# GNN layer with edge softmax: another order of the score steps, of the second softmax part and of the warming before the node steps

**Profiler page.** The page is one execution under the profiler, slowest core; times in us unless marked ns, Lnnn a source line. Parts: engine busy times, 40 slices in busy tenths (PEclk is TensorE's granted clock), DMA queues, the critical chain, the costliest instruction groups (busy, mean ns, idle before and its releaser), DMA issues.

```text
span 1674.4 us, 31273 instructions
## 1 busy us (share of the span) xinstructions
PE 1622.1 (97%) x10507; PEld 1452.2 (87%) x10507; DVE 1512.0 (90%) x4621; ACT 1290.6 (77%) x2370; POOL 1271.3 (76%) x1282
## 2 busy tenths in 40 slices
PE   7989999999979999999999999999999999999997
PEld 6878889877869898999999998989899999999897
DVE  4787899688649999999999999999999999999997
ACT  3676788322448888888888888888888888888884
POOL 7766663266768888888888888888888888888883
PEclk9999999999989999999999999999999999999999
DMA  5988994244357777777777777777777777777752
GB/s 177 340 300 291 329 335 168 58 153 145 122 98 173 178 175 177 175 173 175 172 177 171 178 167 182 171 178 175 176 176 176 173 171 179 170 178 168 178 128 70
DMA packets 95140, 303.79 MB, mean 181 GB/s; under 512 B 16222, under 2 KB 21694, under 8 KB 94980
## 3 DMA queue, kind: packets, MB, share of 16 engines
q0 software_dynamic: 42336, 138.54, 40.7%
q1 hardware_dynamic: 52644, 163.26, 27.9%
HBM read 134.48 MB, written 118.53 MB: 151 GB/s over the span
## 4 chain that ended last, share of the span: by engine, by line
PE 83%; DVE 9%; ACT 4%; issue 2%; DMA 1%; POOL 0%; SPq 0%; POOLq 0%; DVEq 0%; ACTq 0%
PE banks L896 33%; PE banks L885 33%; PE banks L871 5%; PE banks L849 4%; PE banks L364 3%; ACT a_hs L320 2%; PE banks L372 2%; ACT a_hd L320 1%; PE banks L386 1%; DVE a_stats L184 1%; DVE a_hts_lo L238 1%; PE banks L356 1%; DVE a_htd_lo L238 1%; DVE a_cols L229 1%; DVE c_total L919 1%
## 5 line engine op out<-in xcount | busy, mean ns | idle before, releaser
L896 PE MATMUL banks<-d_w_hi,d_act_hi 128*128 128x256 f32 x1564 | 454.1, 290 | 0.0
L896 PE MATMUL banks<-d_w_hi,d_act_lo 128*128 128x256 f32 x1564 | 436.7, 279 | 0.0
L896 PE MATMUL banks<-d_w_lo,d_act_hi 128*128 128x256 f32 x1564 | 436.0, 279 | 0.0
L1100 ACT ACTIVATE vt<-vt,d_zx_nmr,d_zx_rstd 128x256 f32<-128x256 f32 x391 | 223.1, 595 | 142.4 <-POOL d_zx_nmr L1215 142.4
L885 PE MATMUL banks<-d_zt_hi,d_w_hi 128*128 128x512 f32 (+1 forms) x784 | 310.8, 396 | 1.5 <-DVE d_zt_lo L993 1.4
L885 PE MATMUL banks<-d_zt_lo,d_w_hi 128*128 128x512 f32 (+1 forms) x784 | 310.7, 396 | 0.0
L885 PE MATMUL banks<-d_zt_hi,d_w_lo 128*128 128x512 f32 (+1 forms) x784 | 310.5, 396 | 0.0
L896 PEld LDWEIGHTS banks<-d_w_hi,d_act_lo 128*128 128x128 f32 x1564 | 294.6, 188 | 0.0
L896 PEld LDWEIGHTS banks<-d_w_hi,d_act_hi 128*128 128x128 f32 x1564 | 294.4, 188 | 0.0
L896 PEld LDWEIGHTS banks<-d_w_lo,d_act_hi 128*128 128x128 f32 x1564 | 294.0, 188 | 0.0
L1197 POOL TENSOR_TENSOR vt<-vt,d_g_row 128x1024 f32<-128x1024 f32 x98 | 287.9, 2938 | 3.5 <-ACT vt L1100 3.5
(11 more groups left out here) (175 smaller groups left out, 3641.1 us busy)
## 6 DMA issues: line engine op xcount, KB each, us to landing
agg_scratch<-vt SPq DMA_DIRECT2D x100, 512.0 KB
vt<-in_x SPq DMA_DIRECT2D x97, 512.0 KB, 4.3
vt<-agg_scratch POOLq DMA_DIRECT2D x97, 512.0 KB, 5.5
vt<-vt POOLq DMA_DIRECT2D x97, 512.0 KB, 7.4
out<-vt SPq DMA_DIRECT2D x97, 512.0 KB, 2.9
a_xd<-in_x,a_idx POOLq DMA_INDIRECT x98
a_xs<-in_x,a_idx POOLq DMA_INDIRECT x98
score_scratch<-a_score SPq DMA_DIRECT2D x98, 4.0 KB
```

The costliest lines, as they stand in the source:

```text
L896: ins = nc.tensor.matmul(Y[s % 2][:, j, :], a[:, c, j * P:(j + 1) * P], w[:, c, :], start=False, stop=(c == KF - 1 and w is w2_lo), skip_g ...
L1100: ins = nc.scalar.activation(zn[gz % 2][:, j, :], z[gz % ZR][:, j, :], ACT.Identity, bias=zx_nmr[:, at % NR, 0, j:j + 1], scale=zx_rstd[:, ...
```

**Timings so far.**

- median of 3 executions: 1675.93 us (1674.48 to 1676.59)
- profiled execution, own time: 1676.27 us
- its span in the trace: 1674.4 us
- TensorE matmul busy: 1622.1 us (97%)
- VectorE busy: 1512.0 us (90%)
- ScalarE busy: 1290.6 us (77%)
- GpSimd busy: 1271.3 us (76%)
- mean granted TensorE clock: 0.989
- chain that ended last, by engine: PE 83%, DVE 9%, ACT 4%, issue 2%

**Task.**

```python
h = relu(layernorm(x))
Q, K, V = h @ Wq, h @ Wk, h @ Wv
scores = einsum('ehd,ehd->eh', Q[dst], K[src]) * SCALE
w = softmax of scores over the edges of one dst      # exp(s - max), / (sum + 1e-8)
out = zeros.at[dst].add(V[src] * w) @ Wo_w + Wo_b
out = layernorm(h + out, ln1)
ffn = gelu(out @ ffn_w1 + ffn_b1) @ ffn_w2 + ffn_b2
return x + layernorm(out + ffn, ln2)
```

**Modification.**

- Score stage: AHEAD goes from 12 to 2, so that steps 2 to 11 also have the standard order. The steps -2 to 1 are written out, with small shifts on VectorE (in step -1 the statistics of a side come between two low parts) and on ScalarE (in steps 0 and 1 the second side is normalised in one piece).
- Softmax, second part: its first steps begin one message step earlier, its exponentials move from message step 4 to 3 and ahead of the copy of the rows; the four stores of its result each wait for their own part. In message step 10 the cast of the weights stands behind the copy of the rows.
- The matmuls that fill TensorE at the start of the message stage are now 128x128 on the identity.
- Node stage: 60 warming matmuls in place of 48, then a wait for the first rows of the aggregate, then 12 more. The second transpose of the first group goes to another bank, and no longer waits for the low part of the first.

```diff
@@ -110,7 +110,7 @@
         sem("a_std_done"), sem("a_guess_done"), sem("a_square_done"), sem("a_slope_done"))
     cols_done = sem("a_cols_done")
     WARM, IDLE = 88, 18
-    FIRST, AHEAD = -2, 12
+    FIRST, AHEAD = -2, 2
 
     def there(g):
         return 0 <= g < EG
@@ -239,19 +239,22 @@
                                             ALU.subtract).then_inc(lo_done[side], 1)
 
             for s in range(FIRST, EG):
-                if s < AHEAD:
+                if s == FIRST:
+                    statistics(0, (0, 1))
+                    inverse_root(0)
+                    statistics(1, (0,))
+                elif s == -1:
+                    low_part(0, 0)
+                    statistics(1, (1,))
+                    low_part(0, 1)
+                    inverse_root(1)
+                    statistics(2, (0,))
+                elif s < AHEAD:
                     products(s)
-                    if s >= 1:
-                        low_part(s + 1, 0)
-                        head_sums(s)
-                    else:
-                        head_sums(s)
-                        low_part(s + 1, 0)
-                    if s == -1:
-                        low_part(s + 1, 1)
-                    statistics(s + 2, (0, 1) if s == FIRST else (1,))
-                    if s >= 0:
-                        low_part(s + 1, 1)
+                    low_part(s + 1, 0)
+                    head_sums(s)
+                    statistics(s + 2, (1,))
+                    low_part(s + 1, 1)
                     inverse_root(s + 2)
                     statistics(s + 3, (0,))
                 else:
@@ -324,9 +327,12 @@
 
             for s in range(FIRST, EG):
                 key_copy(s, 0)
-                normalise(s + 1, 1, (2, 3))
+                if s == -1 or s >= AHEAD:
+                    normalise(s + 1, 1, (2, 3))
                 key_copy(s, 1)
                 high_part(s + 1, 0)
+                if 0 <= s < AHEAD:
+                    normalise(s + 1, 1, (0, 1, 2, 3))
                 if s >= AHEAD:
                     root(s + 2)
                 if s == 10:
@@ -343,7 +349,8 @@
                 if s == EG - 1:
                     messages.casts(act, 1)
                 normalise(s + 2, 0, (0, 1, 2, 3))
-                normalise(s + 2, 1, (0, 1))
+                if s == FIRST or s >= AHEAD - 1:
+                    normalise(s + 2, 1, (0, 1))
                 if s == softmax.EXP_DURING_SCORES:
                     softmax.scalar(act, 0)
 
@@ -374,7 +381,7 @@
                 return ins
 
             def transpose(g, side):
-                if side == 1 and g <= 1:
+                if side == 1 and g == 0:
                     warm(IDLE)
                 pe.wait_ge(h_done[side], g + 1)
                 if side == 1:
@@ -429,8 +436,8 @@
 
     DURING_SCORES = {12: (0,), 13: (1,), 14: (2,), 16: (3,), 17: (4,), 18: (5,), 19: (6,), 20: (7,), 21: (8,), 22: (9,)}
     EXP_DURING_SCORES = 15
-    DURING_MESSAGES = {2: (0,), 3: (1,), 4: (2,), 5: (3,), 6: (4,), 7: (5, 6), 8: (7, 8), 9: (9,)}
-    EXP_DURING_MESSAGES = 4
+    DURING_MESSAGES = {1: (0,), 2: (1,), 3: (2,), 4: (3,), 5: (4,), 6: (5,), 7: (6,), 8: (7, 8), 9: (9,)}
+    EXP_DURING_MESSAGES = 3
 
     def __init__(self, nc, kept, sem, shared, dst_windows, score_dram, ab_dram, dst):
         self.nc, self.shared = nc, shared
@@ -511,8 +518,9 @@
             sp.wait_ge(self.base_done, p + 1)
             self.to_column(sp, self.base[p][:, 0:SC], self.base_col[:], self.col_in)
         elif k == 9:
-            sp.wait_ge(self.split_done, 4 * (p + 1))
-            for r, part in enumerate((self.b_hi[:, 0:n].bitcast(f32), self.lane[:, 0:n], self.a_hi[:, 0:n].bitcast(f32), self.fall[:, 0:n])):
+            for r, part, at in ((0, self.b_hi[:, 0:n].bitcast(f32), 1), (2, self.a_hi[:, 0:n].bitcast(f32), 2),
+                                (1, self.lane[:, 0:n], 3), (3, self.fall[:, 0:n], 4)):
+                sp.wait_ge(self.split_done, 4 * p + at)
                 sp.dma_start(self.ab_dram[r * H:(r + 1) * H, bass.ds(first, SC * n)].rearrange("h (c e) -> h c e", c=SC), part)\
                   .then_inc(self.shared.ab_out, 16)
 
@@ -682,7 +690,7 @@
     N_IN = 16 * (2 + len(vectors))
     FIRST, LAST = -3, NG + 1
     PREP = 8
-    HEAT = 48
+    HEAT, HEAT_END = 60, 12
     X_FREE = (5, 6, 7, 9, 11, 13)
 
     def there(g):
@@ -690,6 +698,10 @@
 
     def late(g):
         return XE <= g < NG
+
+    def turned(g, k):
+
+        return FF[:, 1, :] if (g, k) == (0, 1) else T
 
     def wide(row, nb):
         return row[:].rearrange("p (j d) -> p j d", j=1).broadcast_to([P, nb, D])
@@ -752,7 +764,7 @@
     def fillers(pe, times):
 
         for n in range(times):
-            nc.tensor.matmul(Y[1][:, 0:2, :], spread[0][:, 0, :], ab[0][:], start=True, stop=True, skip_group_check=True)
+            nc.tensor.matmul(Y[1][:, 0, 0:P], ident[:], ident[:], start=True, stop=True, skip_group_check=True)
 
     def first_products(pe):
         pe.wait_ge(prep, 7)
@@ -858,17 +870,23 @@
         ins.then_inc(bias_ps, 1)
         pe.wait_ge(shared.ident_done, 2)
         pe.wait_ge(prep_d, PREP)
-        for n in range(HEAT):
-            nc.tensor.matmul(FF[:, 2, :], w1_hi[:, 0, 0:P], w1_hi[:, n % KD, :], start=True, stop=True)
+        def heat(times):
+            for n in range(times):
+                nc.tensor.matmul(FF[:, 2, :], w1_hi[:, 0, 0:P], w1_hi[:, n % KD, :], start=True, stop=True)
+
+        heat(HEAT)
+        pe.wait_ge(agg_in[0], 16)
+        heat(HEAT_END)
 
         def transposes(g, k):
             if there(g):
                 if k == 0:
                     pe.wait_ge(zn_done, g + 1)
-                if KD * g + k >= 1:
+                if g >= 1:
                     pe.wait_ge(lo_done, KD * g + k)
+                to = turned(g, k)
                 for j in range(node_blocks(g)):
-                    ins = nc.tensor.transpose(T[:, j * P:(j + 1) * P], zn[g % 2][:, j, k * P:(k + 1) * P], ident[:])
+                    ins = nc.tensor.transpose(to[:, j * P:(j + 1) * P], zn[g % 2][:, j, k * P:(k + 1) * P], ident[:])
                 ins.then_inc(t_done, 1)
 
         for s in range(FIRST, LAST):
@@ -990,7 +1008,7 @@
             if there(g):
                 dve.wait_ge(hi_done, KD * g + k + 1)
                 w_n = node_blocks(g) * P
-                nc.vector.tensor_tensor(zt_lo[:, k, 0:w_n], T[:, 0:w_n], zt_hi[:, k, 0:w_n].bitcast(f32), ALU.subtract)\
+                nc.vector.tensor_tensor(zt_lo[:, k, 0:w_n], turned(g, k)[:, 0:w_n], zt_hi[:, k, 0:w_n].bitcast(f32), ALU.subtract)\
                     .then_inc(lo_done, 1)
 
         for s in range(FIRST, LAST):
@@ -1063,14 +1081,17 @@
 
     def scalar(act):
         for g in range(EG):
-            casts(act, g + 2)
+            if g + 2 != G1:
+                casts(act, g + 2)
+            if g == softmax.EXP_DURING_MESSAGES:
+                softmax.scalar(act, 1)
             act.wait_ge(y_done, g + 1)
             if g >= 4:
                 act.wait_ge(scattered[g % 4], 16 * GT * (g // 4))
             nb = edge_blocks(g)
             nc.scalar.copy(rows[g % 4][:, 0:nb], Y[g % 2][:, 0:nb]).then_inc(rows_done, 1)
-            if g == softmax.EXP_DURING_MESSAGES:
-                softmax.scalar(act, 1)
+            if g + 2 == G1:
+                casts(act, G1)
             if g == XS_FROM + XE:
                 act.wait_ge(e_veps_done, 1)
                 nc.scalar.activation(e_std[:], e_veps[:], ACT.Sqrt).then_inc(e_std_done, 1)
@@ -1130,7 +1151,7 @@
                 if there(s + 1):
                     act.wait_ge(t_done, KD * (s + 1) + k + 1)
                     w_n = node_blocks(s + 1) * P
-                    nc.scalar.activation(zt_hi[:, k, 0:w_n], T[:, 0:w_n], ACT.Identity).then_inc(hi_done, 1)
+                    nc.scalar.activation(zt_hi[:, k, 0:w_n], turned(s + 1, k)[:, 0:w_n], ACT.Identity).then_inc(hi_done, 1)
 
             norm_z((0, 1))
             gelu(0)
```

**After the run.** New time over old: 0.9874, so faster.

The changed kernel takes 1655.61 us (median of 4 executions, 1649.95 to 1656.83) where the kernel before takes 1675.76: ratio 0.9874, 95% interval 0.985 to 0.9897, that is 17 to 25 us less. The profiled execution was the quickest of the four, 1649.95 us, with a mean granted TensorE clock of 0.995 where the other three had 0.991 to 0.992; the trace so shows 26 us of gain, some 6 more than the median.

A forecast was written before the change was run, and what follows sets the result against it. The prediction took three stages to run one behind the other with little overlap, the node steps bound by TensorE and unchanged. Its terms 12 + 6 + 5 = 23 us gave 1653 us, range 1643 to 1667.

The forecast's parts named there:

- Score stage, forecast 12 us: Score stage: ten steps put in the standard order go from 12.2 to 11.0 us each, 12 us less in all.
- The rival, late gathers in every step: Score stage: VectorE waits for late gathers, ten early steps lose 2 us each, ending at 1685 us; no chance given.
- Message stage, forecast 6 us: Message stage: earlier exponentials and separate stores shorten softmax stalls and GpSimd's 10.5 us of waiting, 6 us less.
- Node start, forecast 5 us: Start of node stage: second transposes no longer wait (2.5 us) and the clock probably holds (2.7 us), together 5 us.

**Why the prediction was right.**

The forecast was 1653 us (1643 to 1667), 23 us less, as 12 + 6 + 5 from three stages; measured were 1655.6 us, 20 us less (17 to 25). The main cause of the gain is the order of work in the score stage: AHEAD = 2 alone, the one constant that gives steps 2 to 11 the standard order on VectorE (and an earlier square root on ScalarE; the two were not tried apart), takes the kernel from 1674.4 to 1661.6 us, 12.8 us of it.

- **Score stage, forecast 12 us.** The step said that ten steps would go from 12.2 to 11.0 us, as the steps in the standard order did before. With the whole score part alone the kernel took 1662.9 us in place of 1675.5, 12.6 us less. The size came out by luck, by two errors that cancel. An undisturbed step gains 1.8 us (12.24 to 10.4), not 1.2: the stretch from 172 to 285 us, which was taken for the standard order, began with 16 us in the old order (up to the transpose at 187.93 us the steps take 12.24) and had softmax work in it (steps of up to 11.6 us). Of the 18 us in ten steps part is given back at three places that the forecast did not count. In step 2 VectorE waits 4.1 us for gathered rows. In step 7 it prepares constants for the message stage for 3.4 us, and the step takes 12.3 us as before. Between the transposes of steps 12 and 13 it waits 3.5 us for the scores that the first softmax part loads: that load takes 7.7 us from its issue (169.38 to 177.10 us); before, 7.3 us lay between issue and use and it cost nothing. The written-out start adds nothing that can be measured: it brings step 1 forward by 3 us, and step 2 then waits for its rows and ends only 1 us earlier.
- **The rival, late gathers in every step.** It was to cost 2 us in each of ten steps, as VectorE would wait for rows under full DMA queues. The gathers were late in one step only; the DMA engines gave 349 GB/s where 353 had been reckoned necessary, at a busy share of 0.97.
- **Message stage, forecast 6 us.** The step said that an earlier second softmax part would shorten the waits of GpSimd's scatters for rows. The mechanism held: with the second softmax part moved alone the kernel took 1668.0 us, 7.5 us less, and GpSimd's waiting behind the first row fell from 10.5 to 4.2 us. What the sum left out was the fillers, the matmuls that keep TensorE busy at the start of the stage: changed alone to 128x128 matmuls on the identity, they gave 2.8 us, since the first Wo products then ran at full clock (3.72 us for 16, in place of 6.04). Together 10.3 us, so this term was too small by 4.
- **Node start, forecast 5 us: this is the step that failed.** The forecast took 2.5 us for the second transposes that no longer wait and 2.7 us for the clock, and held that "the clock probably holds". With the node start changed alone the kernel took 1674.9 us in place of 1675.5 (ratio 0.9999, interval 0.999 to 1.0009). The clock did not hold: behind the 72 warming matmuls TensorE was idle for 2.65 us, the granted clock fell to 0.50 within the transposes that followed, and the first products ran 0.43 us apart again. And it would hardly have counted: with warming up to the transposes and between them and the products, these ran 0.23 us apart, and TensorE then waited 2.70 us for the low part behind the first gelu. That gelu starts 28.8 to 29.0 us after the last copy of the rows in the four traces read for it (before, after, and the two with the warming changed), however TensorE is warmed, because ScalarE first normalises two blocks of the second group, for which it waits 5.3 us for GpSimd in the changed order. The forecast counted the first products as on the path; at the start GpSimd and ScalarE set the time. A run with the gelu ahead of that normalising was not made. From the first gelu to the end the trace with the node start alone takes 1188.6 us and that of the kernel before 1190.0; such a 1.4 us is within what the medians leave open.

The three stages measured alone make 12.6 + 10.3 + 0.6 = 23.5 us, and all together 20.2. The interval of the whole, 17 to 25 us, holds both. What spreads the time of the changed kernel from 1650 to 1657 us was seen in two traces only, its own and the one with the clock held at the node start: behind the two waits for DMA in the score stage the clock falls to half, for a few us or longer, or not at all, and the score stage ends at 296.5 or at 301.2 us. That is 4.7 of the 8.2 us between these two traces; the rest lies in the later stages, and what sets it was not tried.

The Trainium skill, in "TensorE: Matmul & The Clock Gate", section "HAM oscillation — how this bites in real kernels", says that waits for DMA between groups of matmuls can bring the clock down, so that the work behind them starts cold. The traces here agree: after 3.69 and 4.61 us of idle behind the late gather the granted clock of 60 to 70 us is 0.83 and 0.66 in two traces, and 1.00 before, where no gather is late. With AHEAD = 2 alone the idle time there was 1.79 us, and the clock stayed at 1.00.

**What to carry to other kernels.**

A rate that is read from a later stretch of the same loop holds other work too: take out what only that stretch does, check where the stretch begins, and look for the loads that the slower steps had hidden, because they appear as new waits when the steps get shorter. Before a start is warmed or brought forward, find the instruction that the first products' result waits for on the other engines; here it stood at the same time after every change to TensorE. A single constant out of a long change may hold the gain: run it alone.

**What the runs showed of the hardware.**

- The granted clock can fall with TensorE never idle. At the start of the messages before, TensorE is busy all the time; it runs nearly only matmuls on 32 rows (spread and fillers, 32x512 in fp32r) from 308.74 us, and the clock goes to 0.61 and 0.54, partly at the lower of its two levels (1.2 of 2.4 GHz). With the fillers alone changed, to 128x128 in fp32, the same stretch stays at 1.00. The fillers differ in rows, columns and type; which of these counts was not tried. Windows of 312 to 320 us, before and with the fillers changed:

```profile
312.00:316.00 4.00, 4.00 (x14) 3.01 (x14) 4.00 (x5) 0.00 (x0) 0.00 (x0) 0.61 0.40 99
316.00:320.00 4.00, 4.00 (x12) 3.23 (x11) 0.43 (x1) 0.00 (x0) 0.00 (x0) 0.54 0.01 1
```
```profile
312.00:316.00 4.00, 4.00 (x25) 3.49 (x26) 4.00 (x6) 0.00 (x0) 0.00 (x0) 1.00 0.41 95
316.00:320.00 4.00, 4.00 (x20) 3.14 (x19) 1.82 (x3) 1.52 (x2) 0.00 (x0) 1.00 0.04 10
```

- An idle stretch of 2.65 us behind 16.6 us of full work was followed by a fall to 0.50 within the transposes that came next; with 0.31 us of idle time left it stayed up. But the length of the idle stretch alone does not tell: behind the load of the scores one of 2.79 us left the clock at 1.00 (the eight transposes took 1.06 us), while one of 3.94 us was followed by the fall (1.94 us).
- A load of 192 KB that SyncE issued between fills of the aggregate table took 7.7 us from its issue to its first use by VectorE, which stood waiting for it, at a DMA share of 0.88 over that time (0.99 in the 4.4 us before).
